# Fillers in idle row groups and a regrouped end of the attention stage, eight cores

## The chip, the cores and the metric

The kernel runs as one program on the 8 cores of one Trainium2 chip. Each core computes 128 rows of the output (half of one of four batches) and nothing is exchanged between cores. The metric is device time in microseconds of the slowest core; 132.78 us is the median of three runs of the kernel before. The chip grants TensorE one of two clocks: rows show it as 1.00 (2.4 GHz) or 0.50 (1.2 GHz). The engines are named as in the profile: PE (TensorE, with PEld for its weight loads), DVE (VectorE), ACT (ScalarE), POOL (GpSimd), SP (the queue that starts the transfers).

## The reference

Four sublayers are added to x in turn: a state-space mixer, a mixture of experts ("m0"), a cross attention and a second mixture of experts ("m1"). The change lies in the cross attention:

```python
q = (x @ Wq).reshape(b, n, 32, 8)              # 32 heads of 8
k, v = split(ctx @ Wkv)                        # 256 context rows
q, k = apply_axial_rope(q, pos), apply_axial_rope(k, ctx_pos)
logits = einsum("bqhd,bkhd->bhqk", q, k) / sqrt(8)
w = softmax(logits, axis=-1)
attn = einsum("bhqk,bkhd->bqhd", w, v)
out = attn.reshape(b, n, 256) @ Wout + bout
```

## The kernel before

Each engine has its own instruction list, written out by hand; semaphores join them. The stages follow each other in the time of the profile: mixer up to 49 us, first experts to 74 us, queries from 75 us, attention scores and values from 78 to 109 us, output product, second experts to the end.

In attention the 32 heads stand as 8 groups `g` of four heads. `place(g)` gives a group one of two tiles and one of four **row groups** of PE, 32 partitions each. There are 16 **units** `n`; `score_unit(n)` names the group and which half of it. For each unit these steps follow:

- `scores(n)` (L1066): 128 queries against 2 heads of 256 keys, an fp32 matmul over 32 partitions with 512 columns, into one of three banks `S1_BANKS`. The trace shows each fp32 matmul as two PE instructions, two passes. Unit n waits until DVE has reduced unit n-3 (`max_done`). DVE takes the row maximum (L838).
- After each four units POOL splits the maxima of 8 heads in three bf16 parts (L431 to L437), `turn_max` (L1075) turns them with four matmuls, and ACT copies them to `m_rows` (L588).
- `shares_scores(n)` (L1086): the same products turned round, keys on the partitions, into one of three banks `S2_BANKS`; it waits for the exponential of unit n-3. `less_max(n)` (L1093, bf16) subtracts the maxima in the same bank.
- ACT takes the exponential (L608) into a ring of 8; `values(n)` (L1105) multiplies by the values, four heads in four column groups, into a bank for each group of four units ("region").
- ACT copies finished regions (L593), `rows_turned` (L1115) turns them, DVE divides by the row sums (L853, L855), `attn_turn` (L1122) and `out_product` (L1129) end the stage.

In the score units 0 and 1 lie in row groups 0 and 1, then 2 and 3 in the same two, 4 to 7 in row groups 2 and 3; from unit 8 on tile 1 begins, with row groups 2, 3, 2, 3, 0, 1, 0, 1. Unit n of the shares lies in the same row group as unit n of the scores. The loop at L1137 sets the order on PE. Its steps take two units of each kind: units 0 to 7 of the scores are steps 0 to 3, with the first `turn_max` at the end of step 3; steps 4 to 7 hold shares of units 0 to 7 beside scores of units 8 to 15; steps 8 to 11 hold shares of units 8 to 15 alone. The values of a unit pair stand one step behind its shares. `keep_warm` (L874) issues bf16 matmuls over all 128 partitions on a zero tile `warm`, whose results nobody reads.

Of the kernel before, what the change touches and what calls it, by code (L numbers as in the profile page):

```python
# [20 lines left out]
ACT = mybir.ActivationFunctionType  # L21
# [4 lines left out]
P = 128  # L26
L = 256
T = P
# [16 lines left out]
BLOCK = 32  # L45
STACK = PARTS * BLOCK
SETS = NH // 4
UNITS = 2 * SETS
SET_PAIRS = SETS // 2
# [24 lines left out]
def place(g):  # L74

    return g // 4, (g + 2 * (g // 4)) % 4
# [20 lines left out]
def program(nc, first, x_batch, mixer_w, x_own, consts, consts_bf, kv, wq, wout, bout, gu0, down0, gu1, down1,  # L97
            out):
    ctx = ExitStack()
    with ctx:  # L100
        def sb(name, shape, dt=F32):
            return ctx.enter_context(nc.sbuf_tensor(name, shape, dt))
# [4 lines left out]
        bank = [ctx.enter_context(nc.psum_tensor(f"bank{i}", [P, 512], F32)) for i in range(8)]  # L107
# [89 lines left out]
        h = sb("h", [P, 2, CW])  # L197
# [9 lines left out]
        k_rot = sb("k_rot", [P, 2, L])  # L207
        k_masked = sb("k_masked", [P, 2, 4, L])
        warm = sb("warm", [P, 512], BF16)
        mean_of = sb("mean_of", [P, 1])  # L210
        one_of = sb("one_of", [P, 1])
        minus_one = sb("minus_one", [P, P], BF16)
        v_ones = sb("v_ones", [P, 2, SETS * 4, BLOCK])

        p_exp = room[:, 0:4096].rearrange("p (r h l) -> p r h l", r=8, h=4)
        q_masked = room[:, 4096:5120].rearrange("p (t h l) -> p t h l", t=2, h=4)
# [4 lines left out]
        m_rows = room[:, 6272:6784].bitcast(BF16).rearrange("p (t h l) -> p t h l", t=2, h=4)  # L221
# [51 lines left out]
        G_BANKS, U_BANKS, T_BANKS = (bank[3], bank[4]), (bank[5], bank[6]), (bank[7], bank[1])  # L273
        Q_BANKS, RSTD_BANK = ((bank[7], bank[0]), (bank[4], bank[6])), bank[5]
        S1_BANKS, S2_BANKS, MT_BANK, O_BANKS = bank[0:3], bank[4:7], bank[7], (bank[3], bank[3], bank[1], bank[2])
        OT_BANKS, AT_BANKS, Z_BANK = (bank[0], bank[7]), (bank[5], bank[6]), bank[3]
        YGATE_BANK, K_BANKS, V_BANK, Q_MEAN_BANK = bank[4], (bank[7], bank[5]), bank[1], bank[0]
        B_WIDE, C_WIDE = 1, 0

# [24 lines left out]
                    if a < end and b > start]  # L304


        LAG_SHARES, LAG_VALUES = 4, 5
        MAX_TURN_AT = {3: 0, 5: 1, 7: 2, 9: 3}
        EXP_RING = 8

        def score_unit(n):

            return 2 * (n // 4) + n % 2, n // 2 % 2

        def group_rows(g):

            tile, group = place(g)
            return tile, slice(group * BLOCK, (group + 1) * BLOCK)

        def pair_rows(i):  # L320

# [118 lines left out]
        def _(act):  # L440
# [161 lines left out]
            for n in range(UNITS):  # L602
                if n % 4 == 2 and n // 4 + 1 < SET_PAIRS:
                    maxima_rows(n // 4 + 1)
                act.wait_ge(s2_ready, n + 1)
                if n >= EXP_RING:
                    act.wait_ge(pv_done, n - EXP_RING + 1)
                ch.then(act.activation(p_exp[:, n % EXP_RING, :, :],  # L608
                                       S2_BANKS[n % 3][:, :].rearrange("p (h l) -> p h l", h=4), ACT.Exp,
                                       scale=SCALE), exp_done)  # L610
                if n == UNITS - 4:
                    region_rows(0, 2)
# [257 lines left out]
        def _(pe):  # L870
# [20 lines left out]
            for e in range(HALVES):  # L891
                pe.matmul(bank[e][:, 0:L + TAPS - 1], w_in[:, e * P:(e + 1) * P], ctx_s[:, :],
                          start=True, stop=True).then_inc(xin_ready, 1)
            keep_warm(9, bank[4])
            pe.wait_ge(ld_mixer, 16)
            for e in range(HALVES):
                pe.wait_ge(u_ready, e + 1)
                last = pe.matmul(bank[2][0:96 + DR, 0:L], w_x[:, e, :], u[:, e, :], start=(e == 0), stop=(e == 1))
# [35 lines left out]
            for e in range(HALVES):  # L934
                pe.matmul(Y_SSM[:, e * P:(e + 1) * P], u[:, e, T:L], diag_d[:, e, :], start=(e == 0), stop=False,
                          skip_group_check=True)
            keep_warm(6, bank[4])
            pe.wait_ge(ygate_ready, HALVES)
            for e in range(HALVES):
                last = pe.transpose(YGATE_BANK[:, e * P:(e + 1) * P], y_gate_t[:, e, :], ident_f[:, :])  # L940
# [5 lines left out]
            for g in range(GROUPS):  # L946
# [4 lines left out]
                for j in range(2):  # L951
# [4 lines left out]
                    for e in range(HALVES):  # L956
                        last = pe.matmul(Y_SSM[:, e * P:(e + 1) * P], hc[:, g % 2, j, e, :], ident_f[:, :], start=False,  # L957
                                         stop=(g == GROUPS - 1 and j == 1), skip_group_check=True)
# [5 lines left out]
                if g == 2:  # L964
                    pe.wait_ge(ld_kv, 16)
                    for t in range(2):
                        last = pe.matmul(V_BANK[:, t * D:(t + 1) * D], ctx_k[:, t * P:(t + 1) * P], w_v, start=True, stop=True)
                    last.then_inc(v_ready, 1)
                elif g == 3:
                    pe.wait_ge(ld_wq, 16)  # L970
                    pe.wait_ge(warm_zero, 2)
                    for e in range(HALVES):
                        last = pe.matmul(Q_MEAN_BANK[:, :], mean_of[:, 0:1].broadcast_to([P, P]), w_q[:, e, :],
                                         start=(e == 0), stop=(e == 1))
                    last.then_inc(q_mean_ready, 1)
                elif g == GROUPS - 2:
                    for to, w in zip(K_BANKS, (w_k, w_k_swapped)):
                        for t in range(2):
                            last = pe.matmul(to[:, t * L:(t + 1) * L], w[:, t * P:(t + 1) * P], ctx_k, start=True, stop=True)
# [80 lines left out]
            def scores(n):  # L1060
                g, half = score_unit(n)
                tile, rows = group_rows(g)
                pe.wait_ge(q_turned, tile + 1)
                if n >= 3:
                    pe.wait_ge(max_done, n - 2)
                pe.matmul(S1_BANKS[n % 3][:, :], q_rot[rows, tile, :], k_masked[rows, tile, 2 * half:2 * half + 2, :],  # L1066
                          start=True, stop=True).then_inc(s1_ready, 1)

            def turn_max(i):
                pe.wait_ge(m_parts_ready, i + 1)  # L1070
                if i:
                    pe.wait_ge(m_copied, i)
                for h_ in range(4):
                    at = (4 * i + h_) * 64
                    last = pe.matmul(MT_BANK[pair_rows(i)[1], h_ * T:(h_ + 1) * T], m_pad[:, at:at + 64], ident_b,  # L1075
                                     start=True, stop=True)
                last.then_inc(m_turned_ready, 1)

            def shares_scores(n):

                tile, rows = group_rows(score_unit(n)[0])
                pe.wait_ge(q_masks, 4 * (tile + 1))
                if n >= 3:
                    pe.wait_ge(exp_done, n - 2)
                kt = score_unit(n)[1]
                pe.matmul(S2_BANKS[n % 3][:, :], k_rot[rows, tile, kt * P:(kt + 1) * P], q_masked[rows, tile, :, :],  # L1086
                          start=True, stop=False)

            def less_max(n):

                tile, rows = group_rows(score_unit(n)[0])
                pe.wait_ge(m_copied, n // 4 + 1)
                pe.matmul(S2_BANKS[n % 3][:, :], minus_one[rows, :], m_rows[rows, tile, :, :], start=False,  # L1093
                          stop=True).then_inc(s2_ready, 1)

            def values(n):

                g, kt = score_unit(n)
                region = g // 2
                at = T if region == 1 else 0  # L1100
                if n == 8:
                    pe.wait_ge(max_done, UNITS)
                pe.wait_ge(exp_done, n + 1)
                for s in range(4):
                    last = pe.matmul(O_BANKS[region][s * BLOCK:(s + 1) * BLOCK, at:at + T], v_ones[:, kt, 4 * g + s, :],  # L1105
                                     p_exp[:, n % EXP_RING, s, :], start=(n in (0, 8, 12)), stop=(n % 4 == 3),
                                     skip_group_check=True)
                last.then_inc(pv_done, 1)

            def rows_turned(r):  # L1110

                half = r // 2
                pe.wait_ge(o_copied, max(r, 1))
                pe.wait_ge(max_done if half == 0 else m_copied, UNITS if half == 0 else SET_PAIRS)
                last = pe.transpose(OT_BANKS[half][:, r % 2 * T:(r % 2 + 1) * T], o_rows[:, r, :], ident_f[:, :])  # L1115
                if r % 2:
                    last.then_inc(o_turned, 1)

            def attn_turn(half):
                pe.wait_ge(attn_ready, half + 1)  # L1120
                pe.wait_ge(exp_done, UNITS - 2 + half)
                pe.transpose(AT_BANKS[half][:, 0:T],  # L1122
                             attn[:, half * NH // 2:(half + 1) * NH // 2, :].rearrange("p h d -> p (h d)"),
                             ident_f[:, :]).then_inc(attn_turned, 1)
# [9 lines left out]
            pe.wait_ge(k_masks, 4)  # L1134
            pe.wait_ge(minus_ready, 1)
            pe.wait_ge(ones_ready, 2)
            for step in range(UNITS // 2 + LAG_SHARES):  # L1137
                shared = range(2 * (step - LAG_SHARES), 2 * (step - LAG_SHARES) + 2) if step >= LAG_SHARES else ()
                for n in shared:
                    shares_scores(n)  # L1140
                if step < UNITS // 2:
                    for n in (2 * step, 2 * step + 1):
                        scores(n)
                if step in MAX_TURN_AT:
                    turn_max(MAX_TURN_AT[step])
                for n in shared:
                    less_max(n)
                if step >= LAG_VALUES:
                    for n in (2 * (step - LAG_VALUES), 2 * (step - LAG_VALUES) + 1):
                        values(n)  # L1150
            for r in range(2):
                rows_turned(r)
            for n in (UNITS - 2, UNITS - 1):
                values(n)
            rows_turned(2)
            attn_turn(0)
            rows_turned(3)
# [115 lines left out]
```

## Time and profile before

| what | value |
|---|---|
| median of three runs | 132.78 us (132.66 to 133.54) |
| the profiled execution | 133.11 us, span of its slowest core (core 3) 131.3 us |
| spans of the eight cores | 130.5 to 131.3 us |
| PE busy | 114.9 us (87%) |
| DVE, ACT, POOL busy | 74.4, 58.3, 40.5 us |
| chain that ended last | PE 60% of the span, DVE 4%, ACT 1% |
| granted clock, mean over a core's span | 0.896 to 0.922 |

The span leaves out 1.8 us that the device time holds beside it. Transfers of weights are done by 48 us of the span, so nothing in attention waits for a DMA. Matmuls are pipelined and their ends are modelled, so a PE that is busy all the time is not a PE at its peak. Times are counted from the start of the core's span.

### The profile page before, as it was taken

What the parts mean: (1) busy time and instruction counts of PE and PEld (TensorE: products, weight loads), DVE (VectorE), ACT (ScalarE), POOL (GpSimd) and SP (SyncE); (2) the same over time, 40 slices, a digit from 0 to 9 for tenths busy, and PEclk for the clock granted to TensorE, in tenths of its full rate; (3) what the DMA queues carried; (4) which work ended last, traced back from release to release, by engine and by line L of the source; (5) the groups of instructions that cost most, each with busy time, mean ns of one, the idle gap of its engine ahead of it and who ended that gap; (6) DMA issues with size and microseconds to landing.
All of it is one profiled execution on the core that took longest, in us unless ns stands there. A gap on an engine that the chain in (4) does not pass through costs nothing.

```text
span 131.3 us, 1748 instructions; the slowest of 8 cores (130.5 to 131.3 us)
## 1 busy us (share of the span) xinstructions
PE 114.9 (87%) x603; PEld 69.2 (53%) x603; DVE 74.4 (57%) x150; ACT 58.3 (44%) x136; POOL 40.5 (31%) x53
## 2 busy tenths in 40 slices
PE   6986960975974869999999999999999999999991
PEld 2533530755834645666789473443454454556880
DVE  0478999999999967622711367743065002572211
ACT  3289891665750307640224534032446472623230
POOL 8323348759399920297000000220203000000000
PEclk9999586586799999999999999555599999999999
DMA  4999999999999700000000000000000000000001
GB/s 113 220 307 296 313 335 339 298 305 350 320 334 320 255 19 0 0 0 0 5 0 0 0 0 0 2 0 5 0 0 0 5 0 0 0 0 2 0 5 40
DMA packets 4601, 13.75 MB, mean 105 GB/s; under 512 B 624, under 2 KB 1520, under 8 KB 4592
## 3 DMA queue, kind: packets, MB, share of 16 engines
q1 hardware_dynamic: 4592, 13.64, 32.7%
q8 instruction: 5, 0.08, 0.3%
q14 instruction: 4, 0.03, 0.1%
HBM read 13.50 MB, written 0.13 MB: 104 GB/s over the span
## 4 chain that ended last, share of the span: by engine, by line
PE 60%; DVE 4%; ACT 1%; issue 0%; DVEq 0%
PE bank L1003 18%; PE bank L1086 9%; PE bank L1024 9%; PE bank L1066 6%; PE bank L1105 4%; PE bank L1016 2%; PE bank L1093 2%; PE bank L874 2%; DVE room L707 2%; PE bank L1075 1%; PE bank L1129 1%; PE bank L1046 1%; PE bank L957 1%; PE bank L883 1%; PE bank L1115 1%
## 5 line engine op out<-in xcount | busy, mean ns | idle before, releaser
L1003 PE MATMUL bank<-w_gu,xnt 128*128 128x384 f32 (+4 forms) x80 | 25.2, 461 | 0.0
L957 PE MATMUL bank<-ident_f,room 128*128 128x128 f32 x64 | 10.9, 327 | 10.4 <-POOL room L393 7.4
L1003 PEld LDWEIGHTS bank<-w_gu,xnt 128*128 128x128 f32 x80 | 14.7, 189 | 8.2 <-issue 0.8
L874 PE MATMUL bank<-warm 128*128 128x512 bf16 x51 | 17.3, 464 | 1.2 <-DVE one_of L633 1.2
L707 DVE TENSOR_TENSOR_SCAN room<-room 128x1024 f32<-128x1024 f32 x6 | 17.9, 3002 | 0.1
L796 DVE SCALAR_TENSOR_TENSOR h<-silu,weight,bank 128x176 f32<-128x176 f32 (+9 forms) x25 | 7.7, 359 | 16.9 <-ACT silu L539 16.8
L957 PEld LDWEIGHTS bank<-ident_f,room 128*128 128x128 f32 x64 | 9.6, 230 | 12.8 <-POOL room L393 9.2
L838 DVE TENSOR_REDUCE mx<-bank 128x2 f32<-128x512 f32 x16 | 10.3, 687 | 9.9 <-PE bank L1066 9.8
L1066 PE MATMUL bank<-k_masked,room 32*128 32x512 f32 x32 | 14.2, 890 | 0.0
L498 ACT ACTIVATE room<-delta,a_col 128x255 f32<-128x255 f32 x32 | 13.4, 496 | 1.4 <-DVE room L707 0.9
L1086 PE MATMUL bank<-room,k_rot 32*128 32x512 f32 x32 | 14.0, 815 | 0.0
L539 ACT ACTIVATE silu<-bank,rstd_m 128x384 f32<-128x384 f32 (+2 forms) x10 | 5.5, 555 | 18.3 <-PE bank L1003 18.3
L1024 PE MATMUL bank<-w_down,ht 128*128 128x256 f32 (+1 forms) x56 | 13.6, 381 | 0.0
L608 ACT ACTIVATE room<-bank 128x512 f32<-128x512 f32 x16 | 8.8, 593 | 6.4 <-PE bank L1093 6.4
L431 POOL CAST m_pad<-mx 128x8 bf16<-128x8 f32 x4 | 1.0, 251 | 34.1 <-DVE mx L838 34.1
L393 POOL TENSOR_TENSOR room<-room,c_wide 128x512 f32<-128x512 f32 x3 | 9.3, 3109 | 6.8 <-DVE room L707 6.8
L1024 PEld LDWEIGHTS bank<-w_down,ht 128*128 128x128 f32 (+1 forms) x56 | 9.9, 190 | 1.3 <-issue 0.3
L874 PEld LDWEIGHTS bank<-warm 128*128 128x128 bf16 x51 | 5.6, 115 | 6.6 <-issue 3.6
L588 ACT ACTIVATE room<-bank 64x512 bf16<-64x512 f32 x4 | 2.4, 592 | 10.2 <-PE bank L1075 10.2
L1066 PEld LDWEIGHTS bank<-k_masked,room 32*128 32x128 f32 x32 | 4.7, 245 | 2.9 <-issue 2.6
L1086 PEld LDWEIGHTS bank<-room,k_rot 32*128 32x128 f32 x32 | 4.5, 231 | 3.3 <-issue 3.1
L1105 PE MATMUL bank<-room,v_ones 128*32 128x128 f32 x128 | 5.7, 300 | 0.0
(165 smaller groups left out, 162.5 us busy)
## 6 DMA issues: line engine op xcount, KB each, us to landing
w_gu<-in_gu SPq DMA_DIRECT2D x6, 768.0 KB, 16.6
w_down<-in_down SPq DMA_DIRECT2D x8, 384.0 KB, 16.5
w_gu<-in_gu SPq DMA_DIRECT2D x1, 777.0 KB, 9.9
w_gu<-in_gu SPq DMA_DIRECT2D x1, 776.0 KB, 16.6
kvs<-in_kv SPq DMA_DIRECT2D x1, 640.0 KB, 6.7
w_q<-in_wq SPq DMA_DIRECT2D x1, 512.0 KB, 7.9
w_down<-in_down SPq DMA_DIRECT2D x2, 256.0 KB, 18.5
w_gu<-in_gu SPq DMA_DIRECT2D x1, 512.0 KB, 16.7
```

Of the source, the lines that this page charges most:

```text
L393: ch.then(pool.tensor_tensor(hc[:, 0, :, :, :], states[:, 0, :, :, T:L], c_wide[:, :, :].unsqueeze(2).broadcast_to([P, 2, HALVES, T]), ALU ...
L498: ins = act.activation(da[:, g % 3, j, e, 1:L], delta[:, e, 1:L], ACT.Exp, scale=a_col[:, e, n:n + 1])
L608: ch.then(act.activation(p_exp[:, n % EXP_RING, :, :], S2_BANKS[n % 3][:, :].rearrange("p (h l) -> p h l", h=4), ACT.Exp, scale=SCALE), ex ...
L707: ch.then(dve.tensor_tensor_scan(states[:, g % 2, :, :, :].rearrange("p j e l -> p (j e l)"), da[:, g % 3, :, :, :].rearrange("p j e l -> ...
L838: ch.then(dve.tensor_reduce(mx[:, at:at + 2], S1_BANKS[n % 3][:, :].rearrange("p (h k) -> p h k", h=2), AX.X, ALU.max), max_done)
L874: pe.matmul(spare[:, 0:FILL], warm[:, 0:P], warm[:, 0:FILL], start=True, stop=True)
L957: last = pe.matmul(Y_SSM[:, e * P:(e + 1) * P], hc[:, g % 2, j, e, :], ident_f[:, :], start=False, stop=(g == GROUPS - 1 and j == 1), skip ...
L1003: last = pe.matmul(banks[c % 2][:, 0:cols.stop - cols.start], xnt[:, e, :], w[:, e, cols], start=(e == 0), stop=(e == 1))
L1024: last = pe.matmul(Y_MOE[:, 0:D], ht[0:rows, c % 2, i, :], w_down[k][0:rows, c * KT + i, :], start=(c == 0 and i == 0), stop=(c == n - 1 a ...
L1066: pe.matmul(S1_BANKS[n % 3][:, :], q_rot[rows, tile, :], k_masked[rows, tile, 2 * half:2 * half + 2, :], start=True, stop=True).then_inc(s ...
L1086: pe.matmul(S2_BANKS[n % 3][:, :], k_rot[rows, tile, kt * P:(kt + 1) * P], q_masked[rows, tile, :, :], start=True, stop=False)
L1105: last = pe.matmul(O_BANKS[region][s * BLOCK:(s + 1) * BLOCK, at:at + T], v_ones[:, kt, 4 * g + s, :], p_exp[:, n % EXP_RING, s, :], start ...
```

## The change

Four things change, all in the attention stage and nearly all on PE.

1. The scores of units 0 to 7 are issued by `scores_filled`. Behind units 0, 1 and behind units 2, 3 it issues six bf16 matmuls on the zero tile in each of the row groups 2 and 3; behind units 4, 5 six in each of the row groups 0 and 1; behind units 6, 7 four in each of these. That is 44 new matmuls of 32 partitions and 512 columns, into banks that are free then (`FILL_BANKS`).
2. The loop is written out, and its end is regrouped: the shares of units 10 to 13 are issued as four, where they were two and two; the third and fourth of the values that follow are issued with the first two (units 10 to 13 together). So what were four steps (two units each) become visits of two, four and two units.
3. Units 8 to 15 of the shares go round four banks (`S2_LATE_BANKS`), one of them the bank of the scores that is free by then. Unit 8 waits for the exponential of unit 5 as before, unit 9 for the last maximum, units 10 to 15 for the exponential four units back.
4. The banks of the turned rows and of the turned attention move, and the semaphores that `rows_turned` and `attn_turn` wait for move with them.

The core of the diff (left out: the added loop lines that only write out the old steps 4 to 8, and lines that give functions a first and a last unit):

```diff
-        OT_BANKS, AT_BANKS, Z_BANK = (bank[0], bank[7]), (bank[5], bank[6]), bank[3]
+        S2_LATE_BANKS = (bank[6], bank[0], bank[4], bank[5])
+        FILL_BANKS = (bank[4], bank[6], bank[3], bank[5])
+        OT_BANKS, AT_BANKS, Z_BANK = (bank[7], bank[0]), (bank[6], bank[4]), bank[3]
...
-        LAG_SHARES, LAG_VALUES = 4, 5
-        MAX_TURN_AT = {3: 0, 5: 1, 7: 2, 9: 3}
...
+        def s2_bank(n):
+
+            return S2_BANKS[n % 3] if n < 8 else S2_LATE_BANKS[n % 4]
...
+            def shares_scores(first, last):
+
+                for n in range(first, last + 1):
+                    g, kt = score_unit(n)
+                    tile, rows = group_rows(g)
+                    pe.wait_ge(q_masks, 4 * (tile + 1))
+                    if n == 9:
+                        pe.wait_ge(max_done, UNITS)
+                    elif n == 8 or n > 9:
+                        pe.wait_ge(exp_done, n - 2 if n == 8 else n - 3)
+                    elif n >= 3:
+                        pe.wait_ge(exp_done, n - 2)
+                    pe.matmul(s2_bank(n)[:, :], k_rot[rows, tile, kt * P:(kt + 1) * P], q_masked[rows, tile, :, :],
+                              start=True, stop=False)
...
             def rows_turned(r):
 
                 half = r // 2
                 pe.wait_ge(o_copied, max(r, 1))
-                pe.wait_ge(max_done if half == 0 else m_copied, UNITS if half == 0 else SET_PAIRS)
+                if half:
+                    pe.wait_ge(exp_done, UNITS - 2)
+                else:
+                    pe.wait_ge(m_copied, SET_PAIRS)
...
             def attn_turn(half):
                 pe.wait_ge(attn_ready, half + 1)
-                pe.wait_ge(exp_done, UNITS - 2 + half)
+                pe.wait_ge(exp_done, UNITS - 3 + 2 * half)
...
-            for step in range(UNITS // 2 + LAG_SHARES):
...
+            def scores_filled(first, groups, n):
+
+                for unit in (first, first + 1):
+                    scores(unit)
+                pe.wait_ge(q_turned, 1 + (first >= 4))
+                for _ in range(n):
+                    for group in groups:
+                        rows = slice(group * BLOCK, (group + 1) * BLOCK)
+                        pe.matmul(FILL_BANKS[group][:, :], warm[rows, 0:P], warm[rows, :], start=True, stop=True)
+
+            scores_filled(0, (2, 3), 6)
+            scores_filled(2, (2, 3), 6)
+            scores_filled(4, (0, 1), 6)
+            scores_filled(6, (0, 1), 4)
+            turn_max(0)
...
+            shares_scores(8, 9)
+            less_max(8, 9)
+            values(6, 7)
+            shares_scores(10, 13)
+            less_max(10, 11)
+            turn_max(3)
+            less_max(12, 13)
+            values(8, 9)
+            shares_scores(14, 15)
+            less_max(14, 15)
+            values(10, 13)
             for r in range(2):
                 rows_turned(r)
-            for n in (UNITS - 2, UNITS - 1):
-                values(n)
+            values(14, 15)
```

The order on PE at the first scores, before (`k_masked,room` are the scores, `consts_b,m_pad` the first turn of the maxima):

```order
L1046 MATMUL bank<-xnt,w_q 128x128 x6
L874 MATMUL bank<-warm 128x512 x2
L1066 MATMUL bank<-k_masked,room 128x512 x8
L1075 MATMUL bank<-consts_b,m_pad 64x128 x4
L1086 MATMUL bank<-room,k_rot 128x512 x2
```

The same place of the changed program (its lines are numbered a little higher; L1159 is the filler):

```order
L1070 MATMUL bank<-k_masked,room 128x512 x2
L1159 MATMUL bank<-warm 128x512 x12
L1070 MATMUL bank<-k_masked,room 128x512 x2
L1159 MATMUL bank<-warm 128x512 x12
L1070 MATMUL bank<-k_masked,room 128x512 x2
L1159 MATMUL bank<-warm 128x512 x12
L1070 MATMUL bank<-k_masked,room 128x512 x2
L1159 MATMUL bank<-warm 128x512 x8
L1079 MATMUL bank<-consts_b,m_pad 64x128 x4
```

The eight scores stood together and now stand in pairs, with fillers between the pairs and ahead of the turn.

The order on PE at the end of the shares, before, from the shares of units 10 and 11 on (`room,k_rot` shares, `room,minus_one` the maxima subtracted, `room,v_ones` values, `ident_f,room` turned rows):

```order
L1086 MATMUL bank<-room,k_rot 128x512 x2
L1075 MATMUL bank<-consts_b,m_pad 64x128 x4
L1093 MATMUL bank<-room,minus_one 128x512 x2
L1105 MATMUL bank<-room,v_ones 32x128 x8
L1086 MATMUL bank<-room,k_rot 128x512 x2
L1093 MATMUL bank<-room,minus_one 128x512 x2
L1105 MATMUL bank<-room,v_ones 32x128 x8
L1086 MATMUL bank<-room,k_rot 128x512 x2
L1093 MATMUL bank<-room,minus_one 128x512 x2
L1105 MATMUL bank<-room,v_ones 32x128 x8
L1115 MATMUL bank<-ident_f,room 128x128 x2
L1105 MATMUL bank<-room,v_ones 32x128 x8
```

And the same place of the changed program:

```order
L1095 MATMUL bank<-room,k_rot 128x512 x4
L1103 MATMUL bank<-room,minus_one 128x512 x2
L1079 MATMUL bank<-consts_b,m_pad 64x128 x4
L1103 MATMUL bank<-room,minus_one 128x512 x2
L1116 MATMUL bank<-room,v_ones 32x128 x8
L1095 MATMUL bank<-room,k_rot 128x512 x2
L1103 MATMUL bank<-room,minus_one 128x512 x2
L1116 MATMUL bank<-room,v_ones 32x128 x16
L1129 MATMUL bank<-ident_f,room 128x128 x2
L1116 MATMUL bank<-room,v_ones 32x128 x8
```

Three visits to the shares became two, the last turn of the maxima stands behind four shares, and the values of four units stand in one run. The lists of the other engines keep their order.

## Rows read from the trace of the kernel before

**Rows 1.** The page's head: the span of the slowest core.

```profile
span 131.3 us, 1748 instructions; the slowest of 8 cores (130.5 to 131.3 us)
```

**Rows 2.** Stretches, core 3: PE, PEld, DVE, ACT, POOL busy (x), PEclk, DMA, GB/s.

```profile
82.00:95.00 13.00, 13.00 (x61) 5.35 (x58) 5.30 (x9) 3.35 (x6) 2.67 (x12) 0.50 0.01 2
95.00:109.00 14.00, 14.00 (x164) 6.63 (x158) 4.48 (x10) 8.25 (x17) 1.02 (x4) 0.98 0.00 1
```

**Rows 3.** Stretches of core 1, the same columns.

```profile
82.00:84.00 2.00, 2.00 (x7) 0.63 (x5) 1.92 (x4) 0.00 (x0) 0.89 (x4) 1.00 0.02 4
82.00:95.00 13.00, 13.00 (x73) 5.27 (x75) 6.19 (x11) 3.67 (x7) 2.68 (x12) 0.61 0.01 2
```

**Rows 4.** Timeline, PE, core 1: start, duration, line, out<-in, tile, count.

```profile
78.59 5.65 PE L1066 MATMUL bank<-k_masked,room 32*128 32x512 f32 x16
84.18 0.41 PE L1075 MATMUL bank<-consts_b,m_pad 128*64 128x128 bf16 x4
```

**Rows 5.** Timeline, core 3, first scores to first shares; idle before and releaser in brackets.

```profile
77.80 0.59 PE L874 MATMUL bank<-warm 128*128 128x512 bf16 x2
78.32 6.60 PE L1066 MATMUL bank<-k_masked,room 32*128 32x512 f32 x16
79.48 3.26 DVE L838 TENSOR_REDUCE mx<-bank 128x2 f32<-128x512 f32 x5 [0.82 <-PE bank L1066]
84.86 0.64 PE L1075 MATMUL bank<-consts_b,m_pad 128*64 128x128 bf16 x4
85.42 1.23 PE L1086 MATMUL bank<-room,k_rot 32*128 32x512 f32 x2
```

**Rows 6.** Timeline, core 3: a whole step at full clock, and the next shares.

```profile
96.11 0.86 PE L1086 MATMUL bank<-room,k_rot 32*128 32x512 f32 x2
97.56 1.29 DVE L838 TENSOR_REDUCE mx<-bank 128x2 f32<-128x512 f32 x2 [1.10 <-PE bank L1066]
97.58 0.41 PE L1075 MATMUL bank<-consts_b,m_pad 128*64 128x128 bf16 x4
97.92 0.39 PE L1093 MATMUL bank<-room,minus_one 32*128 32x512 bf16 x2
98.65 1.08 ACT L608 ACTIVATE room<-bank 128x512 f32<-128x512 f32 x2
98.82 1.23 PE L1086 MATMUL bank<-room,k_rot 32*128 32x512 f32 x3
99.78 0.37 PE L1093 MATMUL bank<-room,minus_one 32*128 32x512 bf16 x1
99.89 0.59 PE L1086 MATMUL bank<-room,k_rot 32*128 32x512 f32 x1
```

**Rows 7.** Timeline, core 3: the last steps of shares and values.

```profile
102.29 0.41 PE L1075 MATMUL bank<-consts_b,m_pad 128*64 128x128 bf16 x4
103.23 1.06 ACT L608 ACTIVATE room<-bank 128x512 f32<-128x512 f32 x2
...
105.76 1.16 PE L1086 MATMUL bank<-room,k_rot 32*128 32x512 f32 x4
106.73 0.41 PE L1093 MATMUL bank<-room,minus_one 32*128 32x512 bf16 x2
107.07 0.64 PE L1105 MATMUL bank<-room,v_ones 128*32 128x128 f32 x16
107.14 1.09 ACT L608 ACTIVATE room<-bank 128x512 f32<-128x512 f32 x2 [0.69 <-PE bank L1093]
108.01 0.69 PE L1105 MATMUL bank<-room,v_ones 128*32 128x128 f32 x16
```

**Rows 8.** Timeline, PE, core 5: its first scores and its last values.

```profile
78.86 5.65 PE L1066 MATMUL bank<-k_masked,room 32*128 32x512 f32 x16
107.44 0.69 PE L1105 MATMUL bank<-room,v_ones 128*32 128x128 f32 x16
```

## What the change does to the time: the prediction

> **What bounds the kernel now.** I read the page's head first: the slowest core spans 131.3 us [rows 1]. Then the stretches of the attention stage with their granted clock. On core 3, from 82 to 95 us, PE is busy in 13.00 of 13.00 us, but its clock is 0.50, which is 1.2 GHz; from 95 to 109 us it is 0.98, full but for the first 0.6 us or so [rows 2]. So the stage runs on a PE that never stands empty and goes at half speed for most of the first half. Core 1 has 1.00 until at least 84 us and 0.61 over the same 13 us [rows 3]. Before the clock falls, PE has only the first scores, 32-partition matmuls in one or two of its four row groups, each unit waiting for a DVE maximum; before it comes back, four row groups work at once and values run over all partitions.
>
> What the clock costs is read from the same work at either level. From the first turn of the maxima to the shares of unit 8 core 3 takes 98.82 - 84.86 = 13.96 us [rows 5, 6], nearly all at half clock. One whole step at full clock, with two shares, two scores, a turn, two subtractions and values, goes from 96.11 to 98.82, 2.71 us [rows 6], and the stretch holds four steps, the first without values. PE then waits for ACT's exponentials, ACT for PE, in turn; DVE's maxima at 0.65 each (two in 1.29) are faster than that. The tail behind the last values, 131.3 - 108.7 = 22.6 us, is not touched.
>
> **The first scores.** The change adds 44 fillers on partitions that are idle. Each streams 512 columns, 0.213 us at 2.4 GHz; the row of two whole-array ones, 0.59 us, agrees with two such and a latency [rows 5]. Where a filler's row group is not wanted, it costs nothing: the cover is the scores and the DVE wait beside it. That two kinds run side by side, the end of [rows 6] shows: a bf16 subtraction starts at 99.78, the fp32 shares of the neighbouring row group at 99.89, before the first can have ended.
>
> One batch has no cover. The second stands in row groups 2 and 3 behind unit 3, and units 4 and 5 want just these. Unit 3 starts one maximum after DVE's first, at about 79.48 + 0.65 + 0.15 = 80.28; six fillers last 1.28, to 81.56. Unit 4 would have started one maximum after unit 3, at 80.92 [rows 5]. (0.15 is what a semaphore wait takes: the first exponential of the pair at 98.65 ends about 99.24, and the shares that wait for it, the third of the passes at 98.82, must start about 99.39 to end at 100.05 [rows 6].) So unit 4 is 0.65 us late, DVE idles that long, and POOL's split and the turn are not sooner. The batches behind units 0, 5 and 7 lie on row groups that the next scores don't use. Core 1, at full clock, needs 84.18 - 78.59 = 5.59 us from first score to turn [rows 4]; with the fillers 6.3. The bounds: 5.6, if all are covered, and 5.6 + 4.7, if fillers run in turn with scores (22 pairs of 0.213). I take 6.3, since the row of the two kinds speaks for side by side. Core 3 needs 84.86 - 78.32 = 6.54 today [rows 5], so this part gives little by itself.
>
> **The steps between, if the clock stays.** The same instructions in the same order, at the rate of [rows 6, 7]. Turn to shares: 0.34 (97.58 to 97.92). The first step and the wait behind it: shares to subtraction 0.97, to exponential 0.41 (105.76, 106.73, 107.14), the exponential 0.59 and the wait 0.15, 2.12 until the shares of unit 3 may start. From a step's second shares to its turn 1.27 (1.47 from 96.11 to 97.58, less 0.2, as two passes in 0.86 start about 0.2 apart), from the turn to the next step 1.24. Together 4.63. The third step: an exponential starts 1.07 after the turn (97.58 to 98.65) and takes 0.59 and 0.15, so its second shares start 0.57 in; then 1.27, and 0.57 for the values: 2.41. In the fourth the second shares wait for unit 4's exponential, which starts as the third step's scores end, 0.29 in; 0.29 + 1.27 + 1.24 = 2.80. Sum: 0.34 + 4.63 + 2.41 + 2.80 = 10.18, against 13.96. The ends for this term: 10.18 (clock kept) and 13.96 (as today). The four steps fill PE at least as well as today's steps from 98.8 to 108 us, which have no scores and keep 2.4 GHz [rows 2], so I take the first.
>
> **The end of the shares.** From the shares of unit 8, today 108.01 + 0.69 - 98.82 = 9.88 us. New: unit 9 waits for the last maximum, which ends at 98.85, 0.03 into this step, and 0.15: 0.18. Its two passes 1.09 (1.16 less the offset of the two at 105.76), then two exponentials, done at 2.40; shares of unit 13 at 2.55. The four units lie in four row groups and run together, which saves a visit, but the last turn now stands behind the fourth: 2.55 + 1.02 = 3.57 (1.27 without the waits of two scores). The exponential of unit 10 starts 0.94 behind the turn (102.29 to 103.23), those of 10 and 11 end at 5.57; shares of unit 15 at 5.72, subtraction 6.69, values of four units 7.03. Today from the values to the last ones takes 0.94 (107.07 to 108.01); a second pair adds 0.5 by estimate, and the last pair 0.69: 9.16 [rows 7]. So 0.7 us less. The bounds: 0, if the turn behind four shares loses what the visit saves, and 1.6, two thirds of a late step of 2.3 us (98.82 to 105.76 holds three). The moved waits of the turned rows and the turned attention are for events that have come by then (the exponentials of units 12 to 14) and cost nothing; if not, the tail waits 0.5 per exponential.
>
> **The sum.** First score to last value: 6.3 + 10.2 + 9.2 = 25.7. Core 3 would end them at 78.32 + 25.7 = 104.0, 4.7 sooner. But the time is that of the slowest of eight. Core 5 begins latest, at 78.86, and holds its clock longer today, so it ends its last values at 108.13 [rows 8]; it gains 3.6 only and becomes the slowest: 104.5 + 22.6 = 127.1 against a span of 131.3. The gain is 4.2. The profiled execution took 133.11, so 128.9; the median of the runs shown is 0.33 lower, so **128.6 us**.
>
> **Rivals.** (A) the forecast, clock kept from 78 us to the end: 128.6, own range 127.2 to 130.0.
>
> (B) The fillers hold the clock through the first scores, and it falls for a stretch in the steps between, which have waits and no fillers. For it: PE waits there in every step. Against: the late steps keep it. Price: a third to two thirds of the 3.8 us that lie between 10.2 and 13.96, so 129.9 to 131.1.
>
> (C) The change doesn't do what it is for: the clock falls near 82 us as today, because PE is already busy without a gap and the fillers add nothing that counts, and comes back when it does now. Then unit 4 is 0.65 late, the last fillers at 0.43 each stand 0.5 in front of the turn, and the end gives 0.7 back: 133.2, no change. The Trainium skill, "TensorE: Matmul & The Clock Gate", in its table on why this matters, ties the low clock to gaps in which PE idles and asks to keep it continuously busy; by that rule 13.00 busy us of 13.00 should have had 2.4 GHz, and fillers beside running matmuls could not help. The trace disagrees with it here: 0.50 at full busy time [rows 2].
>
> (D) On the other side: slower. As C, and the half clock lasts into the fourth step, because the delayed scores push back the work after which it rises today. A third of the 3.8 us more, 1.3: 134.5. It decides if the shares of unit 8 start later than 99.5 on a core that began at 78.3.
>
> (E) Fillers and scores run in turn, with the clock kept: 4.7 instead of 0.65, so 132.6, no change.
>
> **How the numbers follow.** A 0.68, B 0.12, C 0.08, E 0.05, D 0.07. About 1% is what a measurement of this kernel can tell from no change, 131.45 to 134.1. Faster: A and B, 0.80; same: C and E, 0.13; slower: D, 0.07. The range leaves out C, D and E, 0.2 in all: from 126.9, below A's own low end for a fully covered second batch (0.65) and a larger gain at the end, to 131.2, the top of B.
>
> **What would show it.** Granted clock 1.00 from 78 to 95 us on all cores, or B to D hold. The score of unit 4 starting about 3.2 us behind that of unit 0 (today 2.6), first turn at about 6.3; earlier and all fillers are covered, later than 8 and E holds. Shares of unit 8 at 16.5 behind the first score (today 20.5 on core 3). From there to the end of the last values 9.2 against 9.88, with four shares together and an ACT that idles before the last turn. Slowest the core that began attention last. I am wrong if a core shows half clock anywhere in there, or if the steps between stay above 2.8 us at full clock because ACT, not PE, sets them.

## The result, and the profile after

The changed kernel takes 128.85 us (median of four runs, 128.67 to 129.3); the kernel before took 133.01 beside it (four runs, 132.66 to 133.54). The ratio is 0.9689, with a 95% interval of 0.9643 to 0.9735. Forecast were 128.6, with 126.9 to 131.2. The profiled execution took 128.69 us. In some executions some of the cores have a lower clock for most of the span and the time is longer; all times and rows quoted here are of executions and cores without that. The page of the profile begins so, and the fillers have a row of their own among the groups (busy us, mean ns of one, idle before):

```profile
span 126.9 us, 1836 instructions; the slowest of 8 cores (125.7 to 126.9 us)
...
L1159 PE MATMUL bank<-warm 32*128 32x512 bf16 x44 | 5.2, 376 | 0.0
```

The span fell by 4.4 us, from 131.3 [rows 1], with 88 more instructions. The stretches of core 7, the slowest now (columns as in [rows 2]):

```profile
82.00:95.00 13.00, 12.98 (x130) 6.44 (x122) 8.00 (x13) 5.04 (x10) 2.66 (x12) 1.00 0.01 2
95.00:104.20 9.20, 8.52 (x121) 4.48 (x111) 2.05 (x7) 6.21 (x13) 1.02 (x4) 1.00 0.01 2
```

In the same 13 us PE was busy before too, but did 61 instructions at a clock of 0.50 [rows 2] where it now does 130 at 1.00, some 20 of them fillers. All eight cores read 1.00 from their first scores to their last values. The timeline of PE on core 7, from its first scores to the first shares:

```profile
78.65 0.70 PE L1070 MATMUL bank<-k_masked,room 32*128 32x512 f32 x2
78.66 0.82 PE L1159 MATMUL bank<-warm 32*128 32x512 bf16 x6
...
80.66 0.82 PE L1159 MATMUL bank<-warm 32*128 32x512 bf16 x6
81.15 0.59 PE L1070 MATMUL bank<-k_masked,room 32*128 32x512 f32 x1
81.31 0.93 PE L1159 MATMUL bank<-warm 32*128 32x512 bf16 x8
81.96 0.59 PE L1070 MATMUL bank<-k_masked,room 32*128 32x512 f32 x2
...
84.88 0.41 PE L1079 MATMUL bank<-consts_b,m_pad 128*64 128x128 bf16 x4
85.22 0.70 PE L1095 MATMUL bank<-room,k_rot 32*128 32x512 f32 x2
```

Scores and fillers start 0.01 us apart and run beside each other. The second batch begins at 80.66, and unit 4's score stands behind it at 81.96, 3.31 after the first score. DVE on the same core shows the gap that this makes:

```profile
83.01 2.66 DVE L842 TENSOR_REDUCE mx<-bank 128x2 f32<-128x512 f32 x4 [0.55 <-PE bank L1070]
```

The end, PE of core 7 (L1095 shares, L1103 subtractions, L1116 values, L1079 the last turn of the maxima):

```profile
95.16 1.27 PE L1095 MATMUL bank<-room,k_rot 32*128 32x512 f32 x4
...
97.15 1.27 PE L1095 MATMUL bank<-room,k_rot 32*128 32x512 f32 x7
...
98.27 0.59 PE L1095 MATMUL bank<-room,k_rot 32*128 32x512 f32 x1
98.79 0.41 PE L1079 MATMUL bank<-consts_b,m_pad 128*64 128x128 bf16 x4
99.88 0.39 PE L1103 MATMUL bank<-room,minus_one 32*128 32x512 bf16 x2 [0.68 <-ACT room L592]
...
102.17 1.08 PE L1116 MATMUL bank<-room,v_ones 128*32 128x128 f32 x32
...
103.55 0.65 PE L1116 MATMUL bank<-room,v_ones 128*32 128x128 f32 x16
```

The four units 10 to 13 stand together, the turn comes 3.63 us behind the shares of unit 8, and PE then waits 0.68 for ACT's copy of the turned maxima. ACT had been waiting for that turn:

```profile
99.23 0.59 ACT L592 ACTIVATE room<-bank 64x512 bf16<-64x512 f32 x1 [1.61 <-PE bank L1079]
```

The three parts of the stage, in us, as the prediction cuts them:

| part | forecast | before | after, all eight cores |
|---|---|---|---|
| first score to first turn | 6.3 | 5.59 (core 1), 6.54 (core 3) | 6.22 |
| first turn to shares of unit 8 | 10.18 | 13.96 (core 3) | 10.22 to 10.29 |
| shares of unit 8 to end of last values | 9.16 | 9.88 | 9.03 |
| sum | 25.7 | 29.2 to 30.5 | 25.48 to 25.55 |

Core 7 began its scores last of the eight (78.65) and is the slowest; core 3 began first (77.54) and has the shortest span, 125.7.

### The profile page after: what moved, and what is told of

It reads as the page before. It is cut to its first block, busy times and chain, and to the rows that moved or that the text cites. A ratio compares the mean times of both kernels' runs of the same rounds, so it can differ in the third digit from the quotient of the medians.

```text
span 126.9 us, 1836 instructions; the slowest of 8 cores (125.7 to 126.9 us)
## 1 busy us (share of the span) xinstructions
PE 109.0 (86%) x647; PEld 69.0 (54%) x647; DVE 74.0 (58%) x150; ACT 58.1 (46%) x136; POOL 40.7 (32%) x53
## 4 chain that ended last, share of the span: by engine, by line
PE 58%; DVE 4%; ACT 2%; issue 1%; DVEq 0%
PE bank L1007 19%; PE bank L1028 10%; PE bank L1095 7%; PE bank L1070 4%; PE bank L1116 4%; PE bank L1020 2%; PE bank L878 2%; PE bank L1159 2%; DVE room L711 2%; PE bank L1103 1%; PE bank L1079 1%; PE bank L1143 1%; PE bank L1050 1%; PE bank L961 1%; PE bank L887 1%
## 5 line engine op out<-in xcount | busy, mean ns | idle before, releaser
L961 PE MATMUL bank<-ident_f,room 128*128 128x128 f32 x64 | 12.1, 351 | 9.7 <-POOL room L397 8.5
L878 PE MATMUL bank<-warm 128*128 128x512 bf16 x51 | 16.8, 452 | 1.2 <-DVE one_of L637 1.2
L961 PEld LDWEIGHTS bank<-ident_f,room 128*128 128x128 f32 x64 | 10.6, 252 | 12.1 <-POOL room L397 10.3
L1070 PE MATMUL bank<-k_masked,room 32*128 32x512 f32 x32 | 10.9, 619 | 0.0
L1095 PE MATMUL bank<-room,k_rot 32*128 32x512 f32 x32 | 10.4, 630 | 0.0
L558 ACT ACTIVATE ht<-bank 128x384 f32<-128x384 f32 (+2 forms) x10 | 4.5, 453 | 2.0 <-PE bank L1020 2.0
L389 POOL TENSOR_TENSOR room<-du,b_wide 128x1024 f32<-128x1024 f32 x2 | 4.7, 2364 | 2.0 <-DVE du L687 2.0
L1159 PE MATMUL bank<-warm 32*128 32x512 bf16 x44 | 5.2, 376 | 0.0
```

Source lines behind the costliest of these rows:

```text
L878: pe.matmul(spare[:, 0:FILL], warm[:, 0:P], warm[:, 0:FILL], start=True, stop=True)
L1095: pe.matmul(s2_bank(n)[:, :], k_rot[rows, tile, kt * P:(kt + 1) * P], q_masked[rows, tile, :, :], start=True, stop=False)
L1159: pe.matmul(FILL_BANKS[group][:, :], warm[rows, 0:P], warm[rows, :], start=True, stop=True)
```

## The experiments

Theory: the fillers hold the clock, and that is worth 3.7 us on a core like core 3; four shares together are worth 0.85 at the end; the second batch costs 0.65. The rivals: the fillers are not what holds it; the end's gain comes from the fourth bank; fillers are free or not by where they lie. Diffs are against the changed kernel unless said. Where no ratio is given there were too few executions for one.

**No fillers** (e1_no_fill).

```diff
-            scores_filled(0, (2, 3), 6)
-            scores_filled(2, (2, 3), 6)
-            scores_filled(4, (0, 1), 6)
-            scores_filled(6, (0, 1), 4)
+            scores_filled(0, (2, 3), 0)
...
```

> The changed kernel with none of the 44 fillers, the regrouped end kept. If the fillers are what holds the clock: 0.50 from about 82 to 95 us on most cores, first score to first turn 5.6 to 6.5 us, turn to the shares of unit 8 about 14 us as before the change, the end 9.0 us, and 132.3 us (0.7 under the kernel before). If the clock would have stayed without them, or the regrouping brought the gain: clock 1.00, 5.6 + 10.3 + 9.0 us and 128.2 us.

Measured: 132.66 and 133.04 us; the kernel before, beside them, 133.85 in one execution. All eight cores fell to half clock at 82.5 to 85.7 and came back at 94.0 to 96.9. Core 0, stretch 83 to 95:

```profile
83.00:95.00 12.00, 12.00 (x57) 4.53 (x56) 4.35 (x8) 3.35 (x6) 2.13 (x10) 0.51 0.01 2
```

The steps between took 13.54 to 14.42, the end 9.03 to 9.11. Without fillers the clock falls as before: they hold it. The end keeps its gain without them.

**Fillers alone, in the kernel before** (e2_fill_alone; the loop, its end and the three banks as before).

```diff
             for step in range(UNITS // 2 + LAG_SHARES):
...
+                    pe.wait_ge(q_turned, 1 + (step >= 2))
+                    for _ in range((6, 6, 6, 4)[step]):
...
```

> The kernel before with the 44 fillers alone: loop, three banks and visits of two as before. If the two parts add up: clock 1.00 throughout attention, turn to shares of unit 8 at 10.3 us, from there to the end of the last values 9.9 us instead of 9.0, 129.6 to 129.7 us. If the regrouped end brings nothing by itself: 128.9 us. If the clock needs the regrouping too: 131 us or more.

Measured: 129.78 in one execution. In the profiled one six cores have first scores of 6.22, steps between of 10.22 to 10.29 and an end of 9.88 to 9.89. Core 4, its stretch and the end on PE (L1087 shares, L1106 values; their lines are numbered a little lower here):

```profile
82.00:95.00 13.00, 12.98 (x127) 6.41 (x118) 8.09 (x14) 5.53 (x11) 2.94 (x13) 1.00 0.01 2
```

```profile
94.67 1.23 PE L1087 MATMUL bank<-room,k_rot 32*128 32x512 f32 x3
...
95.74 0.59 PE L1087 MATMUL bank<-room,k_rot 32*128 32x512 f32 x1
...
103.86 0.69 PE L1106 MATMUL bank<-room,v_ones 128*32 128x128 f32 x16
```

The two parts of the change add up: the fillers bring all that the steps between gain, and the end is 9.88 (103.86 + 0.69 - 94.67) as in the kernel before, with the fourth pass late again.

**Second batch halved** (e3_second_3), and **all batches halved** (e4_half_fill; its text again in more rounds as e8_half_again).

```diff
-            scores_filled(2, (2, 3), 6)
+            scores_filled(2, (2, 3), 3)
```

> The changed kernel with three fillers per row group instead of six in the second batch. If that batch holds unit 4 up by its last half: unit 4 starts 2.6 to 2.7 us behind unit 0 (3.3 in the changed kernel), first turn 5.6 to 5.7 us behind (6.2), clock kept, 128.3 us. If DVE or POOL sets the turn anyway: 128.8 us. If six fewer fillers lose the clock: some cores at 0.50 behind 82 us and 130 to 133 us.

> The changed kernel with half the fillers (3, 3, 3 and 2 per row group). If half of them hold the clock: as with a short second batch, 128.3 us. If not: 0.50 from 82 to 86 us on to 95 us on some or all cores and 131 to 132.5 us.

Measured: 128.38 and 127.63, one execution each; first score to turn 5.58 on all cores of both, and the clock kept. With 22 fillers, core 0, PE and then DVE:

```profile
78.20 0.70 PE L1070 MATMUL bank<-k_masked,room 32*128 32x512 f32 x2
...
83.78 0.41 PE L1079 MATMUL bank<-consts_b,m_pad 128*64 128x128 bf16 x4
```

```profile
80.56 4.02 DVE L842 TENSOR_REDUCE mx<-bank 128x2 f32<-128x512 f32 x6
```

DVE's maxima now follow each other without the 0.55 of idle time. So the second half of the second batch was the whole 0.64 us, and 22 fillers hold the clock as 44 do.

> The changed kernel with half the fillers (3, 3, 3 and 2 per row group) once more, with more rounds, for an interval against the kernel before. If the second batch's last half was the only cost of the fillers: clock 1.00 through attention on all cores again, first score to first turn 5.6 us, 127.7 to 128.2 us, a ratio of 0.960 to 0.964. If the earlier run met a lucky clock: some cores at 0.50 behind 82 us, 129 to 132 us.

Measured: 128.62 to 129.83, ratio 0.967 (0.9628 to 0.9712), short of what was expected and not to be told from the changed kernel's 0.9689. First scores were 5.58 again and the steps between 10.22 to 10.43. But one core began attention at 79.90 (span 127.4), and core 6 had half clock from 100.5 to 103.9 and an end of 10.54 in place of 9.03 (span 127.0). The time is that of the slowest core, so 0.64 less on every core can be hidden by either.

**The old grouping with the four banks** (e5_two_two).

```diff
-            shares_scores(10, 13)
-            less_max(10, 11)
+            shares_scores(10, 11)
             turn_max(3)
-            less_max(12, 13)
+            less_max(10, 11)
             values(8, 9)
+            shares_scores(12, 13)
+            less_max(12, 13)
+            values(10, 11)
             shares_scores(14, 15)
             less_max(14, 15)
-            values(10, 13)
+            values(12, 13)
```

> The changed kernel with its four banks and 44 fillers, but visits of two, two and two units at the end, as in the kernel before. If the grouping of four brings the gain of the end: 9.9 us from the shares of unit 8 to the end of the last values and 129.6 to 129.7 us. If the fourth bank alone does it: 9.0 us and 128.8 us. If each has a part: about 9.4 us.

Measured: end 9.04 to 9.07, 128.87 to 129.45 us, ratio 0.9669 (0.9641 to 0.9697). Core 4:

```profile
94.29 1.27 PE L1095 MATMUL bank<-room,k_rot 32*128 32x512 f32 x4
...
97.34 0.41 PE L1079 MATMUL bank<-consts_b,m_pad 128*64 128x128 bf16 x4
...
98.57 1.13 PE L1095 MATMUL bank<-room,k_rot 32*128 32x512 f32 x4
...
102.63 0.72 PE L1116 MATMUL bank<-room,v_ones 128*32 128x128 f32 x16
```

Three visits of two with the fourth bank end as soon as the changed order does, within 0.04. The bank alone took 0.81 of the 0.85. Its place can be read in the rows: before, the second unit of a pair waited for an exponential and came late (three passes at 98.82, the fourth at 99.89 [rows 6]); with four banks all four passes stand in one run of 1.27. The grouping, it seems, gains a visit and loses it again, because the turn stands 3.63 behind the shares of unit 8, and here 97.34 - 94.29 = 3.05; e9 below, with the turn at 3.06 and the shares of units 12 and 13 right behind it, bears this out.

**Fillers over all partitions** (e6_whole): each pair of row-group fillers of the halved version is one matmul over 128 partitions.

```diff
-                    for group in groups:
-                        rows = slice(group * BLOCK, (group + 1) * BLOCK)
-                        pe.matmul(FILL_BANKS[group][:, :], warm[rows, 0:P], warm[rows, :], start=True, stop=True)
+                    pe.matmul(FILL_BANKS[groups[0]][:, :], warm[:, 0:P], warm[:, :], start=True, stop=True)
```

> As the half fillers, but each pair of fillers in two idle row groups is replaced by one over all 128 partitions (11 in all, the same stream time). If it is the idle row groups that make them free: the scores wait for them, 0.64 us behind each of three pairs and 0.43 ahead of the turn, in part hidden by DVE; first score to first turn 6.3 to 7.5 us instead of 5.6, clock 1.00, 128.4 to 129.6 us. If fillers cost nothing wherever they stand: 5.6 us and 127.7 us. If whole-array fillers don't hold the clock: 131 us or more.

Measured: 129.93 to 130.74 us, ratio 0.9762 (0.973 to 0.9793), clock kept, first score to turn 7.33 on all cores. Core 0:

```profile
78.04 1.13 PE L1070 MATMUL bank<-k_masked,room 32*128 32x512 f32 x4
79.10 0.82 PE L1157 MATMUL bank<-warm 128*128 128x512 bf16 x3
79.85 1.28 PE L1070 MATMUL bank<-k_masked,room 32*128 32x512 f32 x4
...
85.37 0.41 PE L1079 MATMUL bank<-consts_b,m_pad 128*64 128x128 bf16 x4
```

Here scores and fillers do run in turn. The eleven stream for 11 x 0.213 = 2.35 us by estimate (512 columns each at 2.4 GHz), and 1.75 of it shows (7.33 against 5.58 in e4). Twice as many in idle row groups cost nothing.

**One filler for each row group and batch** (e7_one_each: counts 1, 1, 1, 1; eight in all).

> The changed kernel with a single filler per row group and batch, 8 in all. If so few hold the clock: 5.6 us to the first turn, 127.7 us. If the clock falls on some cores as without fillers: those take 13 to 14 us from the first turn to the shares of unit 8, the others 10.3, and the time is that of the slow ones, 131 to 132.5 us.

Measured: 129.44, 132.14, 132.32, 132.68, 133.35, no interval; the spread is the finding. In one execution four cores fell to half clock at 82.5 to 83.1, three kept it, and one lost it later. Stretches of core 0 and of core 1 in it:

```profile
84.00:95.00 11.00, 11.00 (x57) 4.45 (x57) 3.52 (x6) 3.35 (x6) 1.79 (x8) 0.50 0.01 1
```

```profile
84.00:95.00 11.00, 11.00 (x104) 5.60 (x105) 6.65 (x13) 6.03 (x11) 2.45 (x11) 1.00 0.01 1
```

The same instructions give 57 at one level and 104 at the other. With eight fillers it goes either way, and the time is that of the cores that lost.

**The turn ahead, and the shares of units 12 and 13 right behind it** (e9_turn_early, with the halved fillers).

```diff
-            shares_scores(10, 13)
-            less_max(10, 11)
+            shares_scores(10, 11)
             turn_max(3)
+            less_max(10, 11)
+            shares_scores(12, 13)
             less_max(12, 13)
             values(8, 9)
```

> Half the fillers (3, 3, 3, 2), four banks, and a third order of the end: shares of 10 and 11, the last turn, their subtraction, shares of 12 and 13 in the wait for ACT's copy of the maxima, their subtraction, values of 8 and 9, then as in the changed kernel. If the last turn's place sets the end: turn 3.05 us behind the shares of unit 8 (3.6 in the changed kernel), exponential of unit 10 at 4.0 instead of 4.6, seven exponentials and a copy in a row, the end 8.6 to 8.8 us instead of 9.03, 127.4 to 128.0 us. If ACT's chain or the values behind it set it anyway: 9.0 us.

Measured: 127.57 to 128.85, median 128.04, ratio 0.9582 (0.9552 to 0.9611); the changed kernel on the same chip 128.84 to 129.36, ratio 0.9645 (e12 below). End 8.54 to 8.55 on all eight cores. PE and ACT of core 0:

```profile
93.51 1.28 PE L1095 MATMUL bank<-room,k_rot 32*128 32x512 f32 x4
...
96.57 0.41 PE L1079 MATMUL bank<-consts_b,m_pad 128*64 128x128 bf16 x4
96.91 0.39 PE L1103 MATMUL bank<-room,minus_one 32*128 32x512 bf16 x2
96.91 1.13 PE L1095 MATMUL bank<-room,k_rot 32*128 32x512 f32 x4
...
101.42 0.64 PE L1116 MATMUL bank<-room,v_ones 128*32 128x128 f32 x16
```

```profile
97.01 0.59 ACT L592 ACTIVATE room<-bank 64x512 bf16<-64x512 f32 x1 [1.04 <-PE bank L1079]
97.51 1.54 ACT L612 ACTIVATE room<-bank 128x512 f32<-128x512 f32 x3
```

The turn stands 3.06 behind the first shares again, ACT's idle time ahead of the copy falls from 1.61 to 1.04, and PE has shares to do while the copy runs. This order is 0.49 shorter than the changed one at the end, on every core of the profiled execution. It does not show in the time of the slowest core: e10 below has the same 22 fillers with the changed order, and its ratio is the same, 0.9583 against 0.9582. So the lead on e12 can come from the fillers alone. In three of the six executions of e9 the slowest core has the lowest mean clock of its execution (0.930 to 0.932, where no core is under 0.945 in the three executions of e10 quoted below); no trace of these is kept, so whether the half clock took the gain away stays open.

**The wait behind the last turn filled** (e10_end_fill, halved fillers and the changed order), and **the changed kernel again** (e12_after_again).

```diff
             turn_max(3)
+            keep_warm(2, bank[2])
```

> Half the fillers and the changed kernel's end, with two whole-array fillers behind the last turn, where PE waits for ACT's copy of the maxima. If they lie in that wait: the end stays at 9.03 us on every core, 127.7 to 128.2 us, and no core shows 0.50 between the shares of unit 8 and the last values, as one core did with half the fillers (end 10.5 us). If they are in the way: 9.2 to 9.4 us. If the clock of that stretch is lost for another reason: again a core at 10.5 us.

> The changed kernel itself once more, beside the two others on the same chip. As before: 6.22, 10.2 and 9.03 us on every core, 128.6 to 129.3 us, about 0.65 us above the versions with half the fillers. If it too can lose the clock at its end: a core with 10.5 us or more from the shares of unit 8 to the last values.

Measured: 128.04 to 128.49 (ratio 0.9583, 0.9545 to 0.9621) and 128.84 to 129.36 (0.9645, 0.9606 to 0.9684). In the profiled execution of the first all cores kept the clock, with an end of 9.03 to 9.04, so two whole-array matmuls in the 0.68 of idle time cost nothing. Between the two lie the 0.64 of first scores on each core and 0.8 us of time, though the intervals overlap. In the profiled execution of the second seven cores had an end of 9.03, and core 3 had this:

```profile
95.00:100.80 5.80, 5.12 (x57) 2.42 (x54) 0.59 (x2) 3.73 (x9) 0.42 (x2) 1.00 0.01 3
100.80:104.20 3.40, 3.40 (x42) 1.86 (x42) 0.08 (x1) 1.62 (x4) 0.00 (x0) 0.50 0.00 0
```

Half clock for 3.4 us, an end of 10.54, and the longest span of that execution (127.3; the others 125.6 to 126.5). It lies behind the 0.68 us in which PE waits for ACT, but all cores have that wait and most keep the clock through it. One execution on eight cores doesn't show whether filling it, or the other order, takes this loss away.

## Why the prediction was right, and where it was not

- **The clock.** Right for the stretch that carries the sum: 1.00 from 82 to 95 us on all cores. Rival C, that the fillers add nothing that counts, fell with e1 against the changed kernel. The Trainium skill, "TensorE: Matmul & The Clock Gate", table on why this matters, ties the low clock to gaps in which PE idles. The trace disagrees once more: 0.51 in a stretch where PE was busy for 12.00 of 12.00 us (e1), and 1.00 with fillers that ran beside matmuls already in flight. D falls with C.
- **The first scores, 6.3.** Right, 6.22, and for the reason given: unit 4 stood 3.31 behind the first score (forecast 3.2), and with half of that batch the part is 5.58 (e3, e4). Rival E fell: fillers in turn with scores are seen only where they take the whole array (e6). The Trainium skill, "TensorE: Matmul & The Clock Gate", section on why this matters for your kernels, says that matmuls of few partitions run at once if each lies in a row group of its own; the rows at 78.65 and 78.66 agree.
- **The steps between, 10.18.** Right, 10.22 to 10.29, and in its terms too: on core 7 the first turn starts at 84.88 and the steps behind it at 85.22, 89.93, 92.35 and 95.16, so 0.34, 4.71, 2.42 and 2.81 us (forecast 0.34, 4.63, 2.41 and 2.80). Rows of the late steps at full clock were enough to price the early ones. B did not come here.
- **The end, 9.16.** The size was right (9.03), and so were the places on the way: turn at 3.57 (3.63), ACT idle ahead of it (1.61). **The step that failed is its cause**: "the four units lie in four row groups and run together, which saves a visit". The fourth bank alone gives 9.07 with the old visits, 0.81 of the 0.85 gained; the grouping is worth 0.04, since the later turn takes back what the visit saves, which the prediction held as its lower bound. Its working put the waits of four banks and the grouping into one chain and never worked out the one without the other, so the sum came near though the reason given for it was not the one that counted. With the turn behind the first two of the four (e9) the end is 0.53 shorter than in e5. The upper bound of this term, 1.6, is 1.5 by its own figures (two thirds of 2.3); nothing hangs on it.
- **The slowest core.** Right: the one that began last; its last values ended at 104.20 (forecast 104.5), and the tail behind was 22.7 (22.6). That it began at 78.65, near the 78.86 taken from core 5 before, was luck: in e8 one core began at 79.90, which by itself is over 1 us on the time.
- **"Clock kept from 78 us to the end".** Not in every execution. A form of rival B, in the end and not in the steps between, was seen on one core in e8 and in e12: 10.54 - 9.03 = 1.5 us on that core. In e12 that made it the slowest by 0.8 (127.3 against 126.5); in e8 the core that began late was slower still. Why that core and not the others stays open.

## What to carry to other kernels

Where a stage keeps TensorE busy in one or two row groups and its clock still reads 0.50, matmuls without use in the other row groups can keep the clock up at no cost, as they did here, as long as none stands in a row group that the next real work wants; find the smallest number that holds on every core, and take some more. When a change joins an extra buffer with a new order, time each alone: here the buffer did the work, and the order shortened the end further only once the short step that another engine waits for (the turn) was put ahead of the long ones. And when the time is that of the slowest of eight cores, a gain on every core can still fail to show in it, as in e9.

## What the runs showed of the hardware

- The same program with eight fillers kept the clock on some cores and lost it on others in one execution (57 against 104 instructions in 11 us).
- Filler and score start 0.01 us apart in different row groups, though one is bf16 and the other fp32; fillers over all partitions start only as the scores end (78.04 + 1.13 = 79.17, first filler at 79.10), and the next scores as the fillers end (79.10 + 0.82 = 79.92, next score at 79.85).
- PE at half clock shows no waiting: in e1 and on core 0 of e7 it reads busy for the whole stretch. The busy share alone doesn't tell a core that has lost its clock; the granted clock and the count of instructions do.
